# Two normalised 3x3 convolutions on tiles of 8 rows and 2 column phases, in two halves of the array

**Profile.** How to read it: one execution, slowest core, us unless ns; L and a number is a source line. 1 busy time by engine, 2 the same in 40 slices (tenths; PEclk the granted TensorE clock), 3 DMA queues, 4 the chain that set the end, 5 groups by cost and what they waited for, 6 DMA issues and landing times.

```text
span 4969.5 us, 81099 instructions
## 1 busy us (share of the span) xinstructions
PE 4639.1 (93%) x21216; PEld 2041.3 (41%) x21216; DVE 3045.4 (61%) x3718; ACT 3769.6 (76%) x3581; POOL 3100.0 (62%) x2374
## 2 busy tenths in 40 slices
PE   0689999999999999999999999999999999999999
PEld 0233444444444444444444444444444444444444
DVE  6778666676666666666666666666666665444433
ACT  0567777788777877778777787778777788888886
POOL 0356666666666666666666666666666667666666
PEclk9999999999999999999999999999999999999999
DMA  9998799988999789997899978998799986786577
GB/s 232 269 321 246 213 269 302 273 229 245 285 303 268 224 250 291 305 257 219 259 296 295 253 220 266 300 286 242 230 275 298 274 231 197 236 253 203 145 237 214
DMA packets 369578, 1268.38 MB, mean 255 GB/s; under 512 B 59752, under 2 KB 60136, under 8 KB 369512
## 3 DMA queue, kind: packets, MB, share of 16 engines
q1 hardware_dynamic: 221944, 802.27, 58.9%
q0 software_dynamic: 144128, 465.17, 27.9%
q10 hardware_dynamic: 3440, 0.27, 0.1%
HBM read 796.39 MB, written 459.54 MB: 253 GB/s over the span
## 4 chain that ended last, share of the span: by engine, by line
PE 63%; DMA 16%; issue 8%; DVE 7%; ACT 2%; SPq 2%; POOL 1%; DVEq 1%; POOLq 0%; ACTq 0%
PE conv L513 63%; DMA x_in<-y 8%; DMA x_in<-x 5%; DMA y_cache<-x 3%; DVE y_out L660 2%; ACT high L468 2%; SPq L333 1%; DVE x_moments L580 1%; DVE x_moments L579 1%; DVE y_cache L660 1%; DVE y_moments L677 1%; ACT resid L442 0%; POOL low L307 0%; DVE tmp L632 0%; SPq L344 0%
## 5 line engine op out<-in xcount | busy, mean ns | idle before, releaser
L307 POOL TENSOR_TENSOR low<-x_hat,high 128x1024 f16<-128x1024 f32 x1168 | 2420.9, 2073 | 1380.5 <-ACT high L468 1342.9
L660 DVE SCALAR_TENSOR_TENSOR y_out<-conv,w_unscale,resid 128x1024 f32<-128x1024 f32 x1008 | 1293.5, 1283 | 1392.8 <-PE conv L513 1380.5
L513 PE MATMUL conv<-high,w_high 128*128 128x512 f16 x7008 | 1715.3, 380 | 149.7 <-ACT high L468 135.2
L462 ACT ACTIVATE x_hat<-x_in,affine 128x1024 f32<-128x1024 f32 x1008 | 1249.5, 1240 | 765.5 <-DMA x_in<-y 470.5
L513 PE MATMUL conv<-low,w_high 128*128 128x512 f16 x7008 | 1708.7, 379 | 6.3 <-POOL low L307 6.1
L513 PE MATMUL conv<-high,w_low 128*128 128x512 f16 x7008 | 1712.2, 379 | 0.0
L468 ACT CAST high<-x_hat 128x1024 f16<-128x1024 f32 x1184 | 1222.1, 1032 | 0.5
L442 ACT ACTIVATE resid<-x_in,bias 128x1024 f32<-128x1024 f32 x1008 | 1142.4, 1133 | 68.0 <-DMA x_in<-x 62.7
L513 PEld LDWEIGHTS conv<-high,w_high 128*128 128x128 f16 x7008 | 661.7, 97 | 1041.1 <-issue 172.5
L513 PEld LDWEIGHTS conv<-low,w_high 128*128 128x128 f16 x7008 | 678.8, 97 | 849.7 <-POOL low L307 10.3
L513 PEld LDWEIGHTS conv<-high,w_low 128*128 128x128 f16 x7008 | 680.7, 97 | 843.8 <-issue 6.1
(11 more groups left out here) (57 smaller groups left out, 371.2 us busy)
## 6 DMA issues: line engine op xcount, KB each, us to landing
x_in<-x SPq DMA_DIRECT2D x576, 512.0 KB
out<-y_out POOLq DMA_DIRECT2D x584, 448.0 KB, 5.2
chunks<-x SPq DMA_DIRECT2D x448, 512.0 KB, 6.5
x_in<-y SPq DMA_DIRECT2D x408, 512.0 KB
y<-y_out POOLq DMA_DIRECT2D x416, 448.0 KB, 6.2
y_cache<-x SPq DMA_DIRECT2D x64, 512.0 KB, 16.1
y_cache<-y_cache SPq DMA_DIRECT2D x184, 32.0 KB
y_cache<-y_cache POOLq DMA_DIRECT2D x168, 32.0 KB, 5.0
```

The lines of the kernel that those rows point to most:

```text
L307: eng.tensor_tensor(low[:, slot, 1:W + 1], x_hat[:, slot % 2, :], high[:, slot, 1:W + 1], ALU.subtract).then_inc(low_ready, 1)
L462: nc.scalar.activation(x_hat[:, k.slot % 2, :], src, ACT.Identity, scale=affine[l][:, a:a + 1], bias=affine[l][:, a + 1:a + 2]).then_inc(x ...
L513: last = pe.matmul(conv[:, ps, half, :], w[0:kk, l, kw, :], v[0:kk, k.slot, half * BANK + kw:half * BANK + kw + BANK], start=(part == 0 an ...
L660: nc.vector.scalar_tensor_tensor(dst, conv[:, k.slot % 2, :, :].rearrange("p h n -> p (h n)"), w_unscale[:, l:l + 1], resid[:, k.slot, :], ...
```

**Timings so far.**

| | before |
|---|---|
| median of 3 runs | 4964.42 us (4960.62 to 4964.79) |
| profiled execution: time, span | 4971.2 us, 4969.5 us |
| TensorE matmul, busy | 4639.1 us, 93% |
| ScalarE, busy | 3769.6 us, 76% |
| GpSimd, busy | 3100.0 us, 62% |
| VectorE, busy | 3045.4 us, 61% |
| DMA | 1268.38 MB, mean 255 GB/s |
| the chain that ended last | PE 63%, DMA 16%, issue 8%, DVE 7% |

**Computes.**

```python
def _gn(v, G=4, eps=1e-5):
    B_, C_, H_, W_ = v.shape
    g = v.reshape(B_, G, C_ // G, H_, W_)
    m = jnp.mean(g, axis=(2, 3, 4), keepdims=True)
    s = jnp.var(g, axis=(2, 3, 4), keepdims=True)
    return ((g - m) / jnp.sqrt(s + eps)).reshape(v.shape)
...
x = x + _L0_conv_ref(_gn(x), L0_conv_weight, L0_conv_bias)
x = x + _L1_conv_ref(_gn(x), L1_conv_weight, L1_conv_bias)
```

**Change tried.** A tile is now 32 rows: 2 column phases (even and odd columns) x 8 channels x 8 rows on the partitions, and 4 quarters of 8 rows, 512 points each, along the free dimension. An image has 32 tiles without rows in common, and the host hands x over in that order and puts the output back. A unit is two quarters. Its matmuls have 64 output columns, one group for each phase, in the two halves of the array: 24 for the three products, and 8 for the halo (the row above and the row below each quarter, high twice and low, with a row of ones that brings the bias). The halo rows are copied by DMAs that ScalarE issues, three for each contiguous piece, from the float16 operands into the halo buffer. The output is written over the tile in place. Eight tiles of an image stay on the chip; the others go through a ring of six. All 32 tiles of layer 0 of an image are followed by all 32 of its layer 1 (LAG is 0). The moments of the next image are gathered in both layers. The diff below is cut to the lines that stand after the change; the removed ones are those of the kernel above.

```diff
-ROWS_IN = P // C
-ROWS_OUT = ROWS_IN - 2
-TAPS = 3
-RING = 4
+ROWS = 8
+QUARTERS = 4
+TILE_ROWS = ROWS * QUARTERS
+PHASES = 2
+TILE = QUARTERS * BANK
+UNIT = 2 * BANK
+PHASE_P = P // PHASES
+HALO_P = 32
+LAG = 0
+RESIDENT = 8
+X_RING = 6
+CHUNK_RING = 2
+OPERANDS = 4
+HALOS = 3
+PSUM_RING = 3
...
+def resident_slot(tile):
+    return tile // 2 if tile % 2 == 0 and tile < 2 * RESIDENT else None
+def order_of_tiles(images, tiles):
+    cut = tiles - LAG
+    order = []
+    for b in range(images):
+        order += [(0, b, t, False) for t in range(tiles)]
+        if LAG and b:
+            order.append((1, b - 1, cut - 1, True))
+            order += [(1, b - 1, t, False) for t in range(cut, tiles)]
+        if LAG and b < images - 1:
+            order += [(1, b, t, False) for t in range(cut)]
+            order.append((1, b, cut, True))
+        else:
+            order += [(1, b, t, False) for t in range(tiles)]
+    return order
...
+    streamed_tiles = [t for t in range(TILES) if resident_slot(t) is None]
+    moments_at = {}
+    for n in range(TILES // 2):
+        moments_at[0, 2 * n + 1] = streamed_tiles[n]
+    rest = streamed_tiles[TILES // 2:]
+    for p, t in zip((0, 1, 2, 3, 4, 6, 8, 10), rest):
+        moments_at[1, p] = t
+    for n in range(RESIDENT):
+        moments_at[1, 2 * n + 5] = 2 * n
...
+        x_in = sb("x_in", [P, X_RING, TILE], F32)
+        stay = sb("stay", [P, RESIDENT, TILE], F32)
+        chunks = sb("chunks", [P, CHUNK_RING, TILE], F32)
+        x_hat = sb("x_hat", [P, 2, TILE], F32)
+        high = sb("high", [P, OPERANDS * QUARTERS, BANK + 2], F16)
+        low = sb("low", [P, OPERANDS * QUARTERS, BANK + 2], F16)
+        halo = sb("halo", [P, HALOS, QUARTERS, BANK + 2], F16)
+        x_moments = sb("x_moments", [P, TILES * QUARTERS * 6], F32)
+        y_moments = sb("y_moments", [P, TILES * QUARTERS * 6], F32)
...
+        conv = ctx.enter_context(nc.psum_tensor("conv", [P, PSUM_RING, 2, BANK], F32))
...
+        def halo_pieces(k):
+            q = k.n % OPERANDS * QUARTERS
+            end = OPERANDS * QUARTERS
+            if k.tile == 0:
+                yield True, 1, q, QUARTERS - 1
+            elif q:
+                yield True, 0, q - 1, QUARTERS
             else:
+                yield True, 0, end - 1, 1
+                yield True, 1, q, QUARTERS - 1
+            if k.tile == LAST:
+                yield False, 0, q + 1, QUARTERS - 1
+            elif q + QUARTERS < end:
+                yield False, 0, q + 1, QUARTERS
+            else:
+                yield False, 0, q + 1, QUARTERS - 1
+                yield False, QUARTERS - 1, 0, 1
...
+        def opens(k):
+            return k.tile == 0
...
             def load_tile(k):
+                before = users_of_place(k)
+                if before is None:
+                    sp.wait_ge(x_moments_done, len(streamed_tiles))
+                elif before.ghost:
+                    sp.wait_ge(x_hat_ready, before.n + 1)
                 else:
+                    sp.wait_ge(stored[k.place], 16 * store_number[before.n])
+                    if before.layer == 0:
+                        sp.wait_ge(y_moments_done, 2 * (TILES * before.image + before.tile + 1))
+                source = x
+                if k.layer == 1:
+                    source = y
+                    maker = index[0, k.image, k.tile]
+                    sp.wait_ge(stored[maker.place], 16 * store_number[maker.n])
+                sp.dma_start(x_in[:, k.place, :], source[k.image, k.tile, :, :]
+                             ).then_inc(loaded[k.place], 16)
...
+            def copy_halo(k):
+                h = k.unit // 2 % HALOS
+                act.wait_ge(low_ready, k.n + (2 if k.tile < LAST else 1))
+                act.wait_ge(high_ready, k.n + (2 if k.tile < LAST else 1))
+                if k.unit >= 2 * HALOS:
+                    act.wait_ge(conv_done, k.unit - 2 * HALOS + 2)
+                for above, first, q, n in halo_pieces(k):
+                    row = ROWS - 1 if above else 0
+                    to = 0 if above else HALO_P // 2
+                    for part, operand in enumerate((high, high, low)):
+                        p = part * HALO_P + to
+                        act.dma_start(halo[p:p + HALO_P // 2, h, first:first + n, :],
+                                      operand[row:P:ROWS, q:q + n, :]
+                                      ).then_inc(halo_loaded[h], 16)
+            copied = 0
+            for k in tasks:
                 l = k.layer
+                if opens(k):
+                    while copied < k.n:
+                        if not tasks[copied].ghost:
+                            copy_halo(tasks[copied])
+                        copied += 1
                     act.wait_ge(params_ready[l], k.image + 1)
+                if k.resident:
+                    act.wait_ge(stay_loaded[k.place], 16 * (k.image + 1))
+                else:
+                    act.wait_ge(loaded[k.place], 16 * (k.turn + 1))
+                if k.n >= 2:
+                    act.wait_ge(low_ready, k.n - 1)
+                nc.scalar.activation(x_hat[:, k.n % 2, :], tile_of(k), ACT.Identity,
+                                     scale=affine[l][:, k.image % 2, 0:1],
+                                     bias=affine[l][:, k.image % 2, 1:2]).then_inc(x_hat_ready, 1)
+                if copied < k.n - 1:
+                    if not tasks[copied].ghost:
+                        copy_halo(tasks[copied])
+                    copied += 1
+                act.wait_ge(x_hat_ready, k.n + 1)
+                q = k.n % OPERANDS * QUARTERS
+                if k.n >= OPERANDS:
+                    act.wait_ge(conv_done, tasks[k.n - OPERANDS + 1].unit)
+                    if not tasks[k.n - OPERANDS + 1].ghost:
+                        halo_wait(act, tasks[k.n - OPERANDS + 1])
+                act.copy(high[:, q:q + QUARTERS, 1:BANK + 1],
+                         x_hat[:, k.n % 2, :].rearrange("p (q n) -> p q n", q=QUARTERS)
+                         ).then_inc(high_ready, 1)
+            while copied < len(tasks):
+                copy_halo(tasks[copied])
+                copied += 1
...
+            def convolve(k, u):
+                l, q0 = k.layer, k.n % OPERANDS * QUARTERS
+                h, ring = k.unit // 2 % HALOS, (k.unit + u) % PSUM_RING
+                if k.unit + u >= PSUM_RING:
+                    pe.wait_ge(y_ready, k.unit + u - PSUM_RING + 1)
+                pe.wait_ge(high_ready, k.n + 1)
+                for part, (weights, operand) in enumerate(((w_high, high), (w_low, high),
+                                                           (w_high, low))):
                     if part == 2:
+                        pe.wait_ge(low_ready, k.n + 1)
+                    for shifted in range(2):
+                        for j in range(2):
+                            for ph in range(PHASES):
+                                col = 1 if not shifted else 2 * ph
+                                pe.matmul(conv[ph * PHASE_P:(ph + 1) * PHASE_P, ring, j, :],
+                                          weights[:, l, ph, shifted, :],
+                                          operand[:, q0 + 2 * u + j, col:col + BANK],
+                                          start=(part == 0 and not shifted), stop=False)
+                halo_wait(pe, k)
+                for shifted in range(2):
+                    for j in range(2):
+                        q = 2 * u + j
+                        edge = (1 if k.tile == 0 and q == 0 else
+                                2 if k.tile == LAST and q == QUARTERS - 1 else 0)
+                        for ph in range(PHASES):
+                            col = 1 if not shifted else 2 * ph
+                            end = pe.matmul(conv[ph * PHASE_P:(ph + 1) * PHASE_P, ring, j, :],
+                                            w_halo[:, edge, l, ph, shifted, :],
+                                            halo[:, h, q, col:col + BANK],
+                                            start=False, stop=bool(shifted))
+                end.then_inc(conv_done, 1)
...
+            def evacuate(k, u):
+                l, unit = k.layer, k.unit + u
+                t = moments_at.get((l, k.tile)) if k.image < B - 1 else None
+                part = tile_of(k)[:, u * UNIT:(u + 1) * UNIT]
+                dve.wait_ge(conv_done, unit + 1)
                 nc.vector.scalar_tensor_tensor(
+                    part, conv[:, unit % PSUM_RING, :, :].rearrange("p j n -> p (j n)"),
+                    w_unscale[:, l:l + 1], part, ALU.mult, ALU.add).then_inc(y_ready, 1)
+                if t is not None:
+                    buffer, signal, turn = chunk_place(k, t)
+                    if u == 0:
+                        dve.wait_ge(signal, 16 * turn)
+                    gather(buffer, t, 2 * u, 2)
                 if l == 0:
+                    dve.wait_ge(y_ready, unit + 1)
+                    for j in range(2):
```

(277 more changed lines are left out.)

453 lines of the change are left out of this document (111 added, 342 removed).

**Effect.** Run time went up by 34.1%.

| | before | after |
|---|---|---|
| median, us | 4964.6 (4 runs, 4960.62 to 4976.25) | 6659.95 (4 runs, 6640.24 to 6685.74) |
| ratio to before, 95% interval | | 1.3413 (1.3361 to 1.3465) |
| span of the profiled execution, us | 4969.5 | 6683.9 |
| mean granted clock of TensorE | 0.998 | 0.831 |

The page of the changed kernel: busy totals, slices, the chain that ended last, and the groups that answer to the earlier trace rows (count, busy us and mean ns, idle us and what ended it).

What follows compares the result with a forecast made beforehand. A loop between ScalarE and GpSimd was to bound the kernel: 9.8 us a tile, about 5020 us for 512 tiles, plus about 140 us start and 130 us openings, near 5290 us; 8 in 10 between 4800 and 5750 us.

Steps and rivals of the forecast that it cites:

- The main cause: Loop between ScalarE and GpSimd: cast, low term, halo issues, next cast; 9.8 us a tile, about 5020 us for 512 tiles.
- TensorE left the path: TensorE, 93% of the span before, would need 3.6 ms for 512 tiles and no longer bound the kernel.
- the two halves of the array working side by side: On TensorE, a unit costs 3.5 us and a tile 7.0 us; without overlap over 7000 us, held unlikely.
- The step that failed: Halo copies on ScalarE's queue: 7.5 DMAs a tile at 0.45 us each, 3.4 us a tile.
- handing over, other waits: Handing over within the loop of ScalarE and GpSimd: 0.2 us a tile.
- The openings: At 16 layer openings, finishing earlier tiles and, in half, awaiting y's moments: 5 to 15 us each, 130 us in all.
- The start: Before the loop, the first image's moments are waited for: about 140 us.
- The way by which the kernel could have become faster: Halo issues at 0.34 us, loop 9.0 us, cheap openings: about 4850 us; faster by over 0.2% had chance 0.24.

**Why the prediction had the way right and the time too low.**

**The main cause, as forecast in kind.** The forecast was 5290 us, between 4800 and 5750. The kernel became slower, 6659.95 us against 4964.6, because ScalarE issues about 7.3 small halo DMAs for every tile, and they stand in a loop: cast of the high term on ScalarE, low term on GpSimd, issue of the halo copies of the tile before on ScalarE, next cast. Each step begins behind the one before; together they fill 87% of the chain that ended last. With the copies issued by SyncE the same kernel took 5125.4 us; with only one of the three copies of each piece made 4591.02 us; with the cast set ahead of the issue 5616.17 us.

**TensorE left the path, as forecast.** It was 63% of the chain before and is 3% after. The forecast rested on the two halves of the array working side by side, which shows in TensorE's timeline of the changed kernel:

```profile
2004.41 1.92 PE L402 MATMUL conv<-halo,w_halo 128*64 128x512 f16 x8 [4.53 <-DMA halo<-low]
2006.12 1.92 PE L390 MATMUL conv<-high,w_high 128*64 128x512 f16 x8
2007.82 1.85 PE L390 MATMUL conv<-high,w_low 128*64 128x512 f16 x8
2009.51 1.03 PE L390 MATMUL conv<-low,w_high 128*64 128x512 f16 x8
2010.38 1.03 PE L402 MATMUL conv<-halo,w_halo 128*64 128x512 f16 x8
2011.25 1.03 PE L390 MATMUL conv<-high,w_high 128*64 128x512 f16 x8
```

From 2009.51 on, eight matmuls start every 0.87 us, 0.109 us each, half of the 0.219 us that one of 128 output columns took before. The Trainium skill's page "TensorEngine Tiling (Array Packing)" says under "Key Properties" that tiles of the array operate independently; the trace agrees, by these 0.109 us. Behind the idle time of 4.53 us eight of them take 1.70 us, twice as long: from 2004.40 to 2009.40 the granted clock was 0.50, the lower of its two levels, 1.2 instead of 2.4 GHz, and from 2009.60 to 2013.80 it was 1.00. Such stretches bring the mean granted clock down to 0.831. They are not what made the kernel slow: with TensorE reading a constant halo, and so not waiting for any copy, the clock was 0.876 and the kernel still took 6424.94 us.

**The step that failed: an issue costs 0.45 us.** The forecast took it between the 0.34 us of a plain load on SyncE and the 0.50 to 0.57 us of ScalarE's own queue. It was 0.81 us on average, 0.80 us in the turns inside a layer. Per tile, in these turns:

| term | predicted, us | measured, us |
|---|---|---|
| cast of the high term | 2.06 | 1.90 |
| low term | 4.15 | 3.95 |
| halo issues | 3.4 (7.5 of 0.45) | 6.0 (7.45 of 0.80) |
| handing over, other waits | 0.2 | 0.45 |
| from cast to cast | 9.8 | 12.29 |

The difference in the last line times 512 is about 1270 us of the 1370 us that the prediction of 5290 us was short. The miss has two parts.

- The bare cost is 0.61 us (the median of the 3744 issues), not 0.45: 4.5 us a tile, 1.1 us over the forecast. ScalarE's own queue had it in sight with 0.57 us for a tiny DMA; the 0.34 us of SyncE, of another form of copy, should not have been averaged in. It was the form and not the engine: when SyncE issued the same halo copies, the median was 0.59 us. The Trainium skill's page "Perfetto Trace Analysis", section "DMA Instruction — HWDGE (DVE, Sync)", says that the issuing sequencer is free for its next instruction only after all descriptors have been generated; the trace agrees in so far as ScalarE started no other work during any of the 3744 issues.
- The rest, some 1.5 us a tile, is a neighbour. In most turns GpSimd issues a 1 MB store directly behind the low term, so just as ScalarE begins with the halo copies. Sorted by the time from the start of GpSimd's last store issue to the middle of the halo issue, the single issues of the trace give:

| since the store | 0 to 1 us | 1 to 2 | 2 to 3 | 3 to 4 | 4 to 5 | 12 us or more |
|---|---|---|---|---|---|---|
| mean issue, us | 0.56 | 1.32 | 1.58 | 1.12 | 0.74 | 0.61 |

Turns with and without such a store follow one another in the same execution. In the 383 turns inside a layer with one, a halo issue took 0.84 us and the turn 12.63 us; in the 81 without, 0.61 and 10.66 us. One of the latter, with six issues, in ScalarE's timeline:

```profile
1927.99 1.90 ACT L357 CAST high<-x_hat 128x2048 f16<-128x2048 f32 x1 [7.65 <-issue]
...
1933.96 1.14 ACTq L323 DMA_DIRECT2D halo<-high  x2
1935.13 0.61 ACTq L323 DMA_DIRECT2D halo<-low  x1
1935.77 1.25 ACTq L323 DMA_DIRECT2D halo<-high  x2
1937.05 0.61 ACTq L323 DMA_DIRECT2D halo<-low  x1
1937.78 1.90 ACT L357 CAST high<-x_hat 128x2048 f16<-128x2048 f32 x1 [5.89 <-PE conv L402]
```

It takes 9.8 us; the turn with a store and six issues in the same kernel, from 2012.60 to 2024.21, took 11.6 us. The prediction had no term for the store. With the stores taken from GpSimd and issued by SyncE, an issue took 0.67 us on average, and the kernel 6071.9 us instead of 6659.95. Why a store does this is open.

**The openings were put too low, at 130 us beyond the loop.** The prediction put 5 to 15 us beyond the loop at each of 16 openings of a layer. The 47 turns there (the first three casts of each opening) took 827.2 us, 250 us more than 47 turns of 12.29 us. From the last cast of layer 0 to the first of layer 1 it is 48.6 us on average. One such opening, in the timeline of all engines:

```profile
1305.03 1.90 ACT L357 CAST high<-x_hat 128x2048 f16<-128x2048 f32 x1 [7.69 <-PE conv L402]
...
1313.80 3.37 ACTq L323 DMA_DIRECT2D halo<-high  x2
...
1326.55 1.92 PE L402 MATMUL conv<-halo,w_halo 128*64 128x512 f16 x8 [12.55 <-DMA halo<-low]
...
1343.65 3.62 DVE L511 BATCH_NORM_AGGREGATE mv<-y_moments 128x2 f32<-128x768 f32 x1
...
1351.80 2.09 ACT L343 ACTIVATE x_hat<-stay,affine 128x2048 f32<-128x2048 f32 x1 [44.87 <-DVE tmp L544]
```

The last two halos are copied, TensorE finishes behind them, the moments of y are closed, and only then does ScalarE normalise again. But this is not what made the kernel slow: with eight tiles of the image before put between the layers it still took 6546.87 us.

**The start** was priced at 140 us; the first cast came at 114.3 us, and from the start of the last cast to the end it took another 41.4 us, which had no term of its own. The way by which the kernel could have become faster, an issue of 0.34 us, did not come about: no halo issue of the changed kernel took under 0.498 us.

**What to carry to other kernels.**

A DMA that a compute engine issues costs that engine time which no busy figure shows: count the issues, price them from issues of the same form in a timeline (the same copies took 0.61 us at the median on ScalarE, 0.59 us on SyncE), and look whether they stand between two steps that wait for each other. When every engine is under two thirds busy, read the chain for a loop across engines, and try first to change the order on one engine or to move the issues to an idle one: here that was worth 1044 and 1535 us of 6660. Large stores issued just ahead of small copies can make the copies dearer, here 0.84 instead of 0.61 us for an issue; giving the stores to another queue was worth 588 us.

**What was not expected of the hardware.**

- A halo issue on ScalarE took 0.62 us more than 7 us after any store that GpSimd had issued and 1.58 us two to three us after one (means), 2.56 us at most; the many loads of 1 MB that SyncE issued drew it out little (0.64 us where in the last 7 us only a load had been issued).
- GpSimd's subtraction and ScalarE's cast on 2048 points took 3.95 and 1.90 us, less than twice the 2.07 and 1.03 us on 1024 points.
- The lower clock of TensorE cost next to nothing here, since other engines set the time: 0.876 and 0.831 as mean granted clocks went with nearly the same 12.26 and 12.29 us a tile inside a layer.
